# Attention tables built from one matrix per head inside the patch stage, with split fp32r operands

**Profile.** One profiled execution on the slowest core, in us unless ns is written; L12 is line 12 of the kernel. 1 busy time (PEld: TensorE's weight loads), 2 busy tenths in 40 slices (PEclk: granted clock), 3 DMA queues, 4 the chain that ended last, 5 costly groups with the idle time before them and its releaser, 6 DMA issues. The chain is left out here.

```text
span 1706.0 us, 34885 instructions
## 1 busy us (share of the span) xinstructions
PE 1521.4 (89%) x8918; PEld 1297.1 (76%) x8919; DVE 938.5 (55%) x3152; ACT 684.4 (40%) x1749; POOL 512.2 (30%) x570
## 2 busy tenths in 40 slices
PE   4888399969999999992699999998699999999997
PEld 4778233856666666661589889898599999999997
DVE  1232201235555565553667676676477777777776
ACT  0232112225655564541355555555233333333332
POOL 2456100002555564554000000000244444444442
PEclk8889555558877887785799999999799999999999
DMA  9998200553444454432233333332233333333332
GB/s 219 241 250 159 91 0 0 185 171 104 152 132 149 143 158 137 147 123 75 68 101 99 99 99 99 100 101 86 82 88 99 99 98 98 100 98 98 98 98 63
DMA packets 212403, 196.58 MB, mean 115 GB/s; under 512 B 28318, under 2 KB 204876, under 8 KB 212364
## 3 DMA queue, kind: packets, MB, share of 16 engines
q1 hardware_dynamic: 169996, 141.97, 29.2%
q0 software_dynamic: 19328, 37.51, 8.5%
q10 hardware_dynamic: 23040, 16.65, 3.7%
HBM read 109.85 MB, written 86.18 MB: 115 GB/s over the span
## 5 line engine op out<-in xcount | busy, mean ns | idle before, releaser
L1610 POOL DMA_INDIRECT yy<-ys,sluc x180 | 190.0, 1056 | 79.7 <-issue 44.6
L938 POOL DMA_INDIRECT xs<-x2r,slu x180 | 176.4, 980 | 58.9 <-issue 55.1
L1634 ACT ACTIVATE sgs<-ps_g 128x512 f32<-128x512 f32 x135 | 80.7, 598 | 279.6 <-PE ps_u L42 260.7
L1606 POOL COPY sluc<-gidx 128x4 uint32 (+1 forms) x45 | 9.5, 211 | 598.8 <-DVE gidx L1658 406.1
L1739 PE MATMUL ps_d<-sdn,ph 128*128 128x384 f32 x540 | 156.1, 358 | 1.8 <-DVE oo L1697 1.8
L1741 PE MATMUL ps_d<-sdn,pl 128*128 128x192 f32 x540 | 135.2, 250 | 0.0
L1679 DVE TENSOR_TENSOR pm<-sgs,ps_u 128x512 f32<-128x512 f32 x135 | 92.4, 688 | 69.7 <-issue 34.8
L464 PE MATMUL ps_img<-tokw,img 96*98 96x192 f32 x512 | 108.8, 380 | 17.6 <-DMA img<-in_x 17.6
L464 PEld LDWEIGHTS ps_img<-tokw,img 96*98 96x98 f32 x512 | 101.3, 264 | 25.1 <-DMA img<-in_x 17.9
L1741 PEld LDWEIGHTS ps_d<-sdn,pl 128*128 128x128 f32 x540 | 103.2, 191 | 0.0
L1739 PEld LDWEIGHTS ps_d<-sdn,ph 128*128 128x128 f32 x540 | 101.6, 188 | 2.0 <-issue 2.0
(11 more groups left out here) (299 smaller groups left out, 4594.3 us busy)
## 6 DMA issues: line engine op xcount, KB each, us to landing
xt<-xs SPq DMA_DIRECT2D x186, 96.0 KB
ys<-y SPq DMA_DIRECT2D x186, 96.0 KB
img<-in_x SPq DMA_DIRECT2D x48, 196.0 KB
img<-in_x SPq DMA_DIRECT2D x48, 189.0 KB
h<-hbuf SPq DMA_DIRECT2D x45, 192.0 KB
kqvo<-kqvo SPq DMA_DIRECT2D x45, 192.0 KB
h<-h2s SPq DMA_DIRECT2D x45, 192.0 KB
h2c<-h SPq DMA_DIRECT2D x45, 192.0 KB
```

Source lines behind the costliest of these rows:

```text
L938: nc.gpsimd.indirect_dma_start(scratch["xs"], bass.IndirectOffsetOnAxis(ap=slu[b][:, j:j + 1], axis=0), x2r[b][:, j // 2, :], None).then_i ...
L1610: nc.gpsimd.indirect_dma_start(yy[b][:, j, :], None, scratch["ys"], bass.IndirectOffsetOnAxis(ap=slu[b][:, j:j + 1], axis=0)).then_inc(s_y ...
L1634: nc.scalar.activation(sg[m][:, :], ps_g[m][:, :], ACT.Silu).then_inc(s_sg, 1)
```

**Timings so far.**

| what | us |
|---|---|
| median of 3 runs | 1721.02 (1714.27 to 1730.34) |
| profiled execution, its time | 1708.59 |
| profiled execution, its span | 1706.0 |
| TensorE matmul busy in it | 1521.4 |
| VectorE / ScalarE / GpSimd busy | 938.5 / 684.4 / 512.2 |
| mean granted TensorE clock | 0.858 of full speed |

**Reference program.**

```python
h = concat([cls, patchify(x) @ W + b], 1) + pos_embed           # x: (16, 3, 224, 224), W: (768, 192)
t = basin_coords[x_txt] @ proj_w.T                              # x_txt: (16, 512)
h = concat([h, t / rms(t) * norm_w], 1)                         # (16, 709, 192)

def attn(x):                                                    # x = layernorm(h); 8 heads of 64
    k, v, q = x @ w_key.T, x @ w_value.T, x @ w_query.T
    gate = sigmoid(x @ w_gate.T)
    # fw starts at 0; for every token t, per head:
    #   retrieved[t] = q[t] @ fw                                # for every batch entry
    #   fw = 0.95 * fw + 0.1 * gate[0, t] * outer(k[0, t], v[0, t])   # from entry 0 alone
    return x + retrieved @ w_out.T
h = h + attn(layernorm(h))

y = layernorm(h)                                                # 8 experts of 192, the best 2 of them
routed = sum(gate_e * ((silu(y @ w_gate[e]) * (y @ w_up[e])) @ w_down[e]))
shared = (silu(y @ ws_gate) * (y @ ws_up)) @ ws_down            # 768 wide
h = h + alpha * shared + (1 - alpha) * routed                   # alpha = sigmoid(y @ sg_w + sg_b)
```

**Patch.** attention_tables and the array kqT in DRAM are gone. prepare makes one matrix of 192 x 384 per head from the weights alone (w_key with w_query, w_value with w_out), keeps it in two fp32r parts, and multiplies entry 0's normalized rows with it. This happens in units (one block of up to 128 rows and one head), four after each image from the fifth to the sixteenth. Patches and the patch weights are split into two fp32r parts as well, with three products in place of one. There are two image buffers in place of four, one text accumulator in place of two, and all loops of the stage are unrolled. Stores of hbuf are issued from the sync queue and no longer from ScalarE's. The nine pieces of mixture weights are loaded and split in tokens, in its first nine steps. tokens gets the transposed half of the table by two transposes per chunk and two copies.

Cut to its core:

```diff
-            def images(c, b, r):
-
-                if not (isinstance(c, int) and c < 4):
-                    sp.wait_ge(s_pmm, done2(c - 4))
+            def images(c):
+
+                if c >= 2:
+                    sp.wait_ge(s_iml, c - 1)
                 for s in range(2):
                     for ch in range(3):
-                        src = I["x"][bass.ds(c, 1), ch, :, :].rearrange("b (n i) w -> (b i) n w", i=PX)
+                        src = I["x"][c:c + 1, ch, :, :].rearrange("b (n i) w -> (b i) n w", i=PX)
                         n = SIDE * PX - 8 * s
-                        sp.dma_start(img[b][bass.ds(3 * s + ch, PX, step=6), :, 0:n], src[:, :, 8 * s:8 * s + n]).then_inc(s_img[b], 16)
-            images(0, 0, 0)
-            small()
-            for c in range(1, 4):
-                images(c, c, 0)
-            with sp.Fori(1, B // 4) as i:
-                for u in range(4):
-                    images(4 * i + u, u, i)
-
+                        sp.dma_start(img[c % 2][bass.ds(3 * s + ch, PX, step=6), :, 0:n], src[:, :, 8 * s:8 * s + n]).then_inc(s_img[c % 2], 16)
...
+            for c in range(B):
+                if c + 2 < B:
+                    images(c + 2)
+                sp.wait_ge(s_pst, c + 1)
+                sp.dma_start(hbuf[1:1 + NPATCH, c:c + 1, :].rearrange("(g p) b d -> p (g b) d", p=98), pstage[c % 2][:, :, :]).then_inc(s_pout[c % 2], 16)
+                sp.wait_ge(s_tst, c + 1)
+                sp.dma_start(hbuf[1 + NPATCH:T, c:c + 1, :].rearrange("(p j) b d -> p (j b) d", j=4), tstage[c % 2][:, :, :]).then_inc(s_tout[c % 2], 16)
+                if c == 0:
+                    sp.wait_ge(s_mat, 16)
+                    sp.wait_ge(s_clsout, 16)
+                    sp.wait_ge(s_zout, 32)
+                    sp.wait_ge(s_pout[0], 16)
+                    sp.wait_ge(s_tout[0], 16)
+                    sp.dma_start(h0[:, 0:NF, :], hbuf[0:NF * P, 0, :].rearrange("(k p) d -> p k d", p=P)).then_inc(s_h, 16)
+                    sp.dma_start(h0[0:TAIL, NF, :], hbuf[NF * P:TPAD, 0, :]).then_inc(s_h, 16)
+                if slot_units(c):
+                    rows_out(c - UNIT_SLOT)
...
+            def image_lead(c):
+
+                act.wait_ge(s_img[c % 2], 96 * (c // 2) + 96)
+                if c >= 2:
+                    act.wait_ge(s_pmm, c - 1)
+                nc.scalar.activation(imh[c % 2], img[c % 2][:, :, :], ACT.Copy).then_inc(s_imh, 1)
...
+            for c in range(B):
+                act.wait_ge(s_bT, c + 1)
+                if c >= 2:
+                    act.wait_ge(s_emb, c - 1)
+                nc.scalar.activation(basinT[c % 2][:, :, :], ps_tT[c % 2][:, 0:2 * P].rearrange("p (j n) -> p j n", j=2), ACT.Copy).then_inc(s_bTc, 1)
+                if c + 1 < B:
+                    image_lead(c + 1)
...
+                for u in slot_units(c):
+                    if u % 2 == 0:
+                        k, h = divmod(u, NH)
+                        n = BLK[k]
+                        act.wait_ge(s_unit, u + 1)
+                        if u == 0:
+                            act.wait_ge(s_gs, 2)
+                        q = u // 4
+                        if q >= 2 and u % 4 == 0:
+                            act.wait_ge(s_row[q % 2], 16 * (q // 2))
+                        nc.scalar.activation(rows[q % 2][0:n, h % 4, 0:D], ps_tab[0][0:n, 0:D], ACT.Copy)
+                        nc.scalar.activation(rows[q % 2][0:n, h % 4, D:2 * D], ps_tab[0][0:n, D:2 * D], ACT.Copy,
+                                             scale=gscale[0:n, k, h:h + 1]).then_inc(s_evA, 1)
...
+            def image_rest(c):
+
+                dve.wait_ge(s_imh, c + 1)
+                if c >= 2:
+                    dve.wait_ge(s_pmm, c - 1)
+                nc.vector.tensor_tensor(iml[c % 2], img[c % 2][:, :, :], imh[c % 2].bitcast(F32), ALU.subtract).then_inc(s_iml, 1)
...
+            pe.wait_ge(s_woT, 2)
+            for h in range(NH):
+                m, r = h // 2, slice(h % 2 * DK, (h % 2 + 1) * DK)
+                for blk, (a, b) in enumerate(((0, DA), (DA, D))):
+                    u = 2 * h + blk
+                    if u >= 4:
+                        pe.wait_ge(s_matl, u - 3)
+                    bank = mat_bank[u % 4]
+                    nc.tensor.matmul(bank[0:b - a, 0:D], wk[r, m, a:b], wq[r, m, :], start=True, stop=True)
+                    nc.tensor.matmul(bank[0:b - a, D:2 * D], wv[r, m, a:b], woT[r, m, :], start=True, stop=True).then_inc(s_mat, 1)
...
+                pe.wait_ge(s_iml, c + 1)
+                if c >= 2:
+                    pe.wait_ge(s_pst, c - 1)
+                hi, lo = imh[c % 2], iml[c % 2]
                 for g in range(2):
                     for j in range(8):
-                        px = img[b][:, 7 * g:7 * g + 7, :].rearrange("p n (w j) -> p n w j", j=PX)[:, :, :, j]
-                        last = nc.tensor.matmul(ps_img[b % 2][0:98, g * D:(g + 1) * D], px, tokw[:, j, :],
-                                                start=j == 0, stop=j == 7)
+                        pxh, pxl = (x[:, 7 * g:7 * g + 7, :].rearrange("p n (w j) -> p n w j", j=PX)[:, :, :, j] for x in (hi, lo))
+                        wh, wl = tokh[:, j * D:(j + 1) * D], tokl[:, j * D:(j + 1) * D]
+                        last = mm(nc, ps_img[c % 2][0:98, g * D:(g + 1) * D], [(pxh, wh), (pxh, wl), (pxl, wh)], start=j == 0, stop=j == 7)
...
+                for u in slot_units(c):
+                    k, h = divmod(u, NH)
+                    n, at, t = BLK[k], slice(h * 2 * D, (h + 1) * 2 * D), slice(k * P, k * P + BLK[k])
+                    if u == 1:
+                        pe.wait_ge(s_gt, 2)
+                    if u >= 2:
+                        pe.wait_ge(s_evA if u % 2 == 0 else s_evD, u // 2)
+                    (wah, wal), (wbh, wbl) = mats[0], mats[1]
+                    mm(nc, ps_tab[u % 2][0:n, 0:2 * D],
+                       [(x0h[:, t], wah[:, at]), (x0h[:, t], wal[:, at]), (x0l[:, t], wah[:, at]),
+                        (x0s[:, t], wbh[:, at]), (x0s[:, t], wbl[:, at])]).then_inc(s_unit, 1)
...
-def attention_tables(nc, I, scratch, C):
...
-                sp.dma_start(kqa[b][:, :], at(scratch["kqT"], c)[0:DA, :]).then_inc(s_k_in[b], 16)
-                sp.dma_start(kqb[b][:, :], at(scratch["kqT"], c)[DA:D, :]).then_inc(s_k_in[b], 16)
...
-            pipeline(sp, NCH, RING, [(0, loads), (6, stores), (1, tables)], peel=2)
+            pipeline(sp, NCH, RING, [(0, loads), (0, tables), (6, stores)], peel=2)
...
+            def weights_lead(c, b, r):
+
+                if isinstance(c, int) and c < len(pieces):
+                    act.wait_ge(s_raw[c % 2], landed[c])
+                    nc.scalar.activation(pieces[c][2], pieces[c][1], ACT.Copy).then_inc(s_hi, 1)
+                    if c >= 1 and c + 1 < len(pieces):
+                        act.wait_ge(s_lo, c)
+                        load_weights(c + 1)
+
+            def k_columns(c, b, r):
+                act.wait_ge(s_kTp, done(c))
+
+                act.wait_ge(s_scp, free(c))
+                nc.scalar.activation(kqa[b][:, :], ps_kT[:, 0:P], ACT.Copy)
+                nc.scalar.activation(kqb[b][:, :], ps_kT[0:DB, P:2 * P], ACT.Copy).then_inc(s_kT, 1)
...
+            def weights_rest(c, b, r):
+
+                if isinstance(c, int) and c < len(pieces):
+                    dve.wait_ge(s_hi, c + 1)
+                    nc.vector.tensor_tensor(pieces[c][3], pieces[c][1], pieces[c][2].bitcast(F32), ALU.subtract).then_inc(s_lo, 1)
...
+            def k_transposes(c, b, r):
+                pe.wait_ge(s_k_in[b], 16 * r + 16)
+
+                pe.wait_ge(s_kT, done(c - 1))
+                nc.tensor.transpose(ps_kT[:, 0:P], kqvo[b][:, 0:DA], ident[:, :])
+                nc.tensor.transpose(ps_kT[0:DB, P:2 * P], kqvo[b][:, DA:D], ident[:, :]).then_inc(s_kTp, 1)
```

More of the change, by code:

```diff
@@ L83, in prepare @@
     sems = []
+    NF = TPAD // P
+    TAIL = TPAD - NF * P
+    BLK = [P] * NF + [TAIL]
+    NB = NF + 1
+    X0T_SLOT, GATE_SLOT, UNIT_SLOT = 3, 3, 4
     with ctx:
@@ L93, in sem @@
             return sems[-1]
-        raw = [sb(f"raw{n}", [P, 1536]) for n in range(2)]
-        img = [sb(f"img{n}", [96, SIDE, SIDE * PX]) for n in range(4)]
-        tokw = sb("tokw", [96, 8, D])
+        img = [sb(f"img{n}", [96, SIDE, SIDE * PX]) for n in range(2)]
+        wide = SIDE * SIDE * PX
+        imh, iml = ([W["late"][0:96, n * wide:(n + 1) * wide].rearrange("p (n w) -> p n w", n=SIDE) for n in (k, k + 2)]
+                    for k in range(2))
+        tokh = sb("tokh", [96, 8 * D], F32R)
+        tokl = sb("tokl", [96, 8 * D], F32R)
         posb = sb("posb", [98, 2, D])
@@ L111, in prepare @@
         ids_ok = sb("ids_ok", [P, B, 4], U32)
-        idc = [sb(f"idc{n}", [P, 4], U32) for n in range(2)]
         basin = [sb(f"basin{n}", [P, 4, BASIN]) for n in range(2)]
         basinT = [sb(f"basinT{n}", [P, 2, P]) for n in range(2)]
-        sq = [sb(f"sq{n}", [P, 4, D]) for n in range(2)]
```

(174 more changed lines are left out.)

580 lines of the change are left out of this document (183 added, 397 removed).

**Estimate beforehand.** Making token rows was taken as transfer-bound, the tables and token stage as TensorE-bound. Joint stage 125 us shorter, 35 us given back in tokens: net 90 us less, 1631 us, range 1585 to 1690 us.

**After the run.** The edit saved 2.9% of the run time.

The changed kernel takes 1665.9 us (median of 10 runs), the kernel before 1714.11 us beside it (10 runs): a ratio of 0.9705, with a 95% interval of 0.9671 to 0.9739. That is about 48 us less, where 90 us were forecast.

A forecast was written before the change was run, and what follows sets the result against it.

The forecast's parts named there:

- This step, that the stage goes and cheaper work comes: Attention tables: their 185.6 us stage goes, shorter work enters the patch stage; joint end near 245 us instead of 370.
- 0.95 us forecast for a unit: Joint stage: a table unit is five passes of 384 columns at 0.19 us; 48 units are 46 us.
- 48 passes of 192 columns, about 0.09 us each, so about 4.5 us: Patches: TensorE time of one split image, in place of 5.83 us in 32 fp32 passes.
- a side case in which the stage falls to 0.50: Joint stage at half clock, tables serialised: lasts 360 us, kernel about 1745 us; slower by over 1% had chance 0.07.
- About 30 us before the first patch: Start of the joint stage: attention weights, their transposes and 16 head products take about 30 us.
- 12 us an image: Joint stage: time per image, instead of 9, with two image buffers and table evictions between text work.
- The expected stretch of transfers: Patch stage: taken as transfer-bound, DMA busy 1.04 at 224 GB/s; transfers to stay near the same, some 15 us more.
- Given back in the token stage: 35 us: Token stage: loss set against the 125 us saved, about 25 us for transposes and about 10 us for mixture weights.
- the stage is TensorE-bound: Token stage: TensorE busy 359.4 of 360 us, so 180 added transpose records lengthen it by about 25 us.
- The second term: Token stage: loading the mixture weights in its first chunks adds about 10 us.

**Why the prediction was right or wrong.**

The range (1585 to 1690 us) held the time and the direction was right. The gain came out at 48 us where 90 were expected: the patch and table work together ended 72.5 us earlier and not 125, and the token stage gave back 22.5 us and not 35. The second figure was near only because two errors in it cancel, as shown below.

**Main cause of the gain: a TensorE stage of its own, at half clock, gave way to fewer and shorter passes.** Before, the attention tables took 185.6 us behind the patch stage, at a granted clock of 0.50. The new formulation needs about 25 us for the head matrices (the first products start at 16 us and the last end at 40 us) and 48 units of five passes. With all units run after the images they took 48 us, and the kernel only 12 us more (1677.53 against 1665.9 us), so it is the cheaper work and not the place between the images that pays. Cheaper has two parts that no run separates. An estimate: at the lower clock level, with 0.32 us a pass as measured in the changed kernel, 240 passes are 77 us, and with the head matrices 102 us, where the old stage had TensorE busy for 162.3 us (the transposes of entry 0's rows and the gates, which both kernels make, are in the second figure alone). So about 60 us are less work, and the rest is the higher clock (0.94 for the units run by themselves, against 0.50) and fewer gaps. With the new tables kept and the split of the patches undone, patches and tables together ended at 229.9 us instead of 370, and the kernel took 1588.42 us. This step, that the stage goes and cheaper work comes, was right; 0.95 us forecast for a unit is close to the 1.0 us measured.

**Main cause of the smaller size: the split patches cost time instead of saving it.** They cost 77.5 us (1665.9 against 1588.42 us with the patches back in fp32, no split work on ScalarE and VectorE, and a third image buffer). The step that failed is "48 passes of 192 columns, about 0.09 us each, so about 4.5 us". The 0.09 us were read from passes of the last stage, whose 128 weights lie side by side. In the patches the 98 weights of a load lie 16 numbers (64 bytes) apart, and a pass takes 0.174 us at full clock, and the same at half; 48 of them take 8.35 us, where the 32 fp32 passes took 5.7 to 5.8 at full clock. That is 62 us over 16 images against the forecast. The count of passes went up and the price of a pass did not go down. With the same split work and the weights side by side a pass took 0.09 us at full clock, and the kernel 1622.52 us against 1661.69 us with them apart. So the layout is 39 us of the cost. The 34 us that are left between 1622.52 and 1588.42 us (TensorE there waits for evictions of table units, ScalarE for images) were not taken apart further.

The Trainium skill, "SBUF — State Buffer", section "Door 1: The DMA port swizzle (why `[64,N]` ≈ `[32,N]`)", says that SBUF is read in 16-byte lines and that each access which moves on to another line costs extra, so that four fp32 numbers is as far as one can stride for free. By that page a stride of 64 bytes pays on every weight. The runs agree at full clock: 0.27 us for three passes side by side, 0.51 us with 64 bytes between the weights. Strides in between, and so the limit of four numbers, were not run.

**The clock was taken as given.** The sum had passes at full clock and a side case in which the stage falls to 0.50. It did neither: from 100 to 280 us it ran at 0.71. The records show the fall inside the patches and the return inside the table units. Three runs point the same way: 0.54 for split patches without units between them (TensorE was also idle there for 22 of 126 us), 1.00 with fp32 patches, 0.90 with split patches whose weights lie side by side. At the lower clock a table pass takes 0.32 us instead of 0.17 and eight text passes 1.65 us instead of 0.92. So with the split patches their neighbours are slow too: an image takes 15 us instead of 10.6, of which 2.6 are the patches themselves. With one of the three products dropped there are again 32 passes an image, as in fp32, but strided and at a clock of 0.76: the kernel got 26 us faster, not 77.5. That TensorE's array stands still between such passes and the clock follows from it is argued from these rows, not shown by itself. It fits the Trainium skill, "TensorE: Matmul & The Clock Gate", section "What's actually happening", by which the clock is set from how busy the engine has recently been. In the changed kernel it fell although the profile shows TensorE busy 120 of 120 us.

**About 30 us before the first patch.** It was 50 us: the first patch pass starts at 50.10 us. The 16 half-matrices took 1.5 us each, and the first image was split only after them (43.8 to 50 us). Undersized by 20 us.

**12 us an image.** It was about 15 for the images with units, by the slow patches and the lower clock. The expected stretch of transfers did not come about: DMA share 0.61 at 148 GB/s.

**Given back in the token stage: 35 us, 25 for the transposes and 10 for the mixture weights.** It was 22.5 us in the profiled executions, and both terms were wrong. The failed step behind the first is "the stage is TensorE-bound", so that what the transposes add to TensorE is added to the stage. They do cost TensorE 0.62 us a chunk (22.9 us in 37 chunks; 90 more records in the stage, where 180 were forecast), but from the first chunk's writes to xs to the last chunk's it is 374.6 us against 375.6 before. TensorE is now busy 311 of 340 us where it was 339. In the six other kernels with this token stage the same stretch took 372.9 to 388.3 us, so the transposes cost between nothing and 13 us; the clock was also higher after (0.84 against 0.80 over these 340 us), which may hide some of it. The second term was too small. The first chunk reached xs 67.9 us into the stage instead of 44.5, 23 us later, and in the six other kernels 64.2 to 66.0 us. The rows at the start of the stage show ScalarE waiting until 306.76 us for the first weight piece to land and working on the first chunk only at 310.21 us, 12.3 us into the stage against 4.9 before; the next pieces are split between the following chunks. How much of the 23 us is the pieces and how much the low clock there (0.50 in the first 22 us and 0.61 in the 15 us behind them; before, 0.56 in the first 22 us and 0.96 in the 23 us behind them) was not tested. In the steady part VectorE has a large wait for the store of h2s, 68.5 us in 340, which was not among the largest before. The change also moved these stores behind the table loads on the same queue. Whether that order makes the wait was not tested, and the steady part shows no loss by it.

**What to carry to other kernels.**

Before splitting fp32 into three fp32r products, look at how the weights of a load lie. With weights 64 bytes apart the pass here took 0.174 us at full clock in fp32r and about as much in fp32 (5.72 us for 32), so 48 passes in place of 32 lost; lay the weights side by side, or keep fp32. Fp32 patches with the weights side by side were not run. (At half clock fp32 patches are dearer: an image took 10.05 us in the kernel before at a clock of 0.53, against 8.35 split.) A price for a pass must be read from passes whose weights have the same layout, not only the same columns. And a stage in which TensorE is "busy" all the time can still run at a low clock that goes with its own passes: compare the start-to-start times of its records with the granted clock before calling it full. Nor does work added to a TensorE that is busy 339 of 340 us have to lengthen the stage: here 0.62 us a chunk did not show in the pace.

**What the runs showed of the hardware.**

- With 98 weights 64 bytes apart a pass of 192 columns takes 0.174 us at both clock levels; side by side it takes 0.09 us at the higher level (2.4 GHz) and 0.17 us at the lower (1.2 GHz: with all 16 columns split and laid side by side, records at 260.29 and 260.79 us are three passes apart). So the layout costs at the higher level alone.
- Writing the split result 784 bytes apart instead of in a row raised ScalarE's pass over 96x3136 numbers from 2.81 to 5.95 us, and VectorE's from 3.42 to 5.86 us.
- The granted clock that the profile prints can be wrong at the start of a span. In the changed kernel it says 1.00 from 0 to 90 us, while eight text passes took 1.65 us at 58.69 and at 84.11 us, as they do at 0.50, and the patch records have the length of the lower level (0.37 to 0.38 us) until 87.9 us; before the change such eight took 0.92 us. A row of the changed kernel, then one of the kernel before:

```profile
58.69 1.65 PE L610 MATMUL ps_emb<-projT,basinT 64*128 64x192 f32 x8
```

```profile
160.85 0.92 PE L494 MATMUL ps_emb<-projT,basinT 64*128 64x192 f32 x8
```

So the head matrices, too, were most likely made at the lower level.
